# Second experts: the token transposes issued two experts ahead, their copies ahead of the gate

## The diff under test

On TensorE `tokens_in` is called for expert k + 2 instead of k + 1, and directly behind the product of expert k instead of at the end of the tile. Two calls stand ahead of the loop instead of one. On VectorE `tokens_T` of expert k + 1 comes first in tile k, ahead of `gate` of k, instead of behind `gate_T` of k - 1. Nothing is added to or taken from the work of an expert; the streams of SP, ScalarE and POOL are unchanged.

```diff
                    start=True, stop=True).then_inc(s_hps, 1)
+                if i * RING + k + 2 < E1:
+                    tokens_in(u.shift(2), q)
                 if earlier(i, k, 2):
                     out1(u.shift(-2), q, i, k - 2)
                 if earlier(i, k, 1):
                     if q == 1:
                         over_t(u.shift(-1), i * (RING // 2) + k // 2)
                     glu_t(u.shift(-1), 1 - q)
-                if more:
-                    tokens_in(u.shift(1), 1 - q)
...
-            tokens_in(Unit(TILES0, 0, RING, 0), 0)
+            for k in range(2):
+                tokens_in(Unit(TILES0, 0, RING, k), k)
             ring_rounds(pe, E1, tile1, end1)
...
             def tile1(i, k, more):
                 u = Unit(TILES0, i, RING, k)
+                if more:
+                    tokens_T(u.shift(1), 1 - k % 2)
                 gate(u, k % 2)
                 if earlier(i, k, 2):
                     result1(i, k, 2)
                 if earlier(i, k, 1):
                     gate_T(u.shift(-1), (k - 1) % 2)
-                if more:
-                    tokens_T(u.shift(1), 1 - k % 2)
                 if k % 2 == 1:
                     over_T(i * (RING // 2) + k // 2)
```

## What the kernel has to compute

```
logits = x @ router_w                          # 8192 tokens, 64 experts
top_p, top_i = top_k(softmax(logits), 4)
buf[e, slot] = x[token]                        # up to 128 rows for each expert
h1 = buf[e] @ w1[e]                            # 128 x 128
g  = silu(h1[:, :64]) * h1[:, 64:]
y[e] = g @ w2[e]                               # 128 x 128
out[token] += top_p * y[e, slot]               # added over the token's four picks
```

## The kernel as it stood

| | |
|---|---|
| median of the runs shown | 2547.68 us |
| the profiled execution | 2546.86 us |
| its span, first to last instruction | 2545.1 us |
| TensorE busy, share of the span | 2252.1 us, 88% |
| VectorE busy | 1950.9 us, 77% |
| ScalarE busy | 1633.4 us, 64% |
| POOL busy | 1534.1 us, 60% |
| mean granted clock of TensorE | 0.936 |

### Its profile

The page is one execution under the profiler, slowest core; times in us unless marked ns, Lnnn a source line. Parts: engine busy times, 40 slices in busy tenths (PEclk is TensorE's granted clock), DMA queues, the critical chain, the costliest instruction groups (busy, mean ns, idle before and its releaser), DMA issues. The chain is left out here.

```text
span 2545.1 us, 87868 instructions
## 1 busy us (share of the span) xinstructions
PE 2252.1 (88%) x31528; PEld 1772.2 (70%) x31528; DVE 1950.9 (77%) x6038; ACT 1633.4 (64%) x3410; POOL 1534.1 (60%) x2510
## 2 busy tenths in 40 slices
PE   6999899958878999999999999999999999984755
PEld 5777677737876777777777777777777777763543
DVE  4778788756665788888888888888888888864558
ACT  4656566524544778888787787778788777763210
POOL 1555455543543577777677776776767777654456
PEclk9999999979988999999999999999999999995675
DMA  6333432112210011000000000000000000001247
GB/s 146 94 72 78 61 80 74 44 31 59 55 36 6 5 49 62 32 11 10 8 8 7 7 5 7 6 6 6 6 6 5 6 7 5 4 2 25 59 134 240
DMA packets 147867, 99.61 MB, mean 39 GB/s; under 512 B 47690, under 2 KB 129646, under 8 KB 147054
## 3 DMA queue, kind: packets, MB, share of 16 engines
q1 hardware_dynamic: 130798, 78.24, 12.4%
q0 software_dynamic: 16640, 15.76, 2.1%
HBM read 51.59 MB, written 56.80 MB: 43 GB/s over the span
## 5 line engine op out<-in xcount | busy, mean ns | idle before, releaser
L1267 POOL DMA_INDIRECT xs_d<-xpay,dest x256 | 267.4, 1045 | 138.5 <-issue 133.7
L1688 DVE TENSOR_REDUCE rdx<-core 128x16 f32<-128x1920 f32 (+1 forms) x128 | 282.8, 2209 | 54.3 <-PE core L806 54.2
L1169 POOL TENSOR_SCALAR st_h<-st_h 128x1 f32<-128x1 f32 x192 | 43.9, 229 | 354.7 <-DVE st_h L1366 354.5
L1107 ACT ACTIVATE kbd<-core 128x1024 f32<-128x1024 f32 (+1 forms) x256 | 245.8, 1011 | 8.4 <-PE core L844 8.4
L839 PE MATMUL core<-qT,pTm 32*128 32x128 f32 (+1 forms) x4096 | 194.9, 306 | 0.4 <-ACT nm3T L1093 0.4
L806 PEld LDWEIGHTS core<-pTm,qT 32*128 32x128 f32 x4096 | 125.9, 186 | 97.8 <-ACT qT L1111 93.2
L877 PE MATMUL bank<-li,shared 128*128 128x128 f32 x1024 | 147.2, 288 | 34.6 <-ACT shared L1129 34.4
L839 PEld LDWEIGHTS core<-qT,pTm 32*128 32x128 f32 (+1 forms) x4096 | 162.1, 186 | 19.2 <-issue 10.5
L1129 ACT ACT_TABLE_LOAD x128 | 164.2, 1283 | 2.2
L792 PE MATMUL bank<-yT,wk 128*128 128x128 f32 (+1 forms) x1024 | 146.4, 285 | 19.4 <-DVE denT L1627 17.1
L877 PEld LDWEIGHTS bank<-li,shared 128*128 128x128 f32 x1024 | 125.6, 193 | 50.4 <-ACT shared L1129 46.3
(11 more groups left out here) (243 smaller groups left out, 6986.0 us busy)
## 6 DMA issues: line engine op xcount, KB each, us to landing
c_d<-zeros SPq DMA_DIRECT2D x64, 256.0 KB
big<-c_d SPq DMA_DIRECT2D x64, 256.0 KB
big<-in_w SPq DMA_DIRECT2D x3, 2048.0 KB, 8.7
qT<-xs_d SPq DMA_DIRECT2D x72, 64.0 KB
vS<-xs_d SPq DMA_DIRECT2D x64, 65.0 KB, 1.9
xs_d<-zeros SPq DMA_DIRECT2D x8, 512.0 KB
yb<-y_d SPq DMA_DIRECT2D x64, 64.0 KB, 1.8
xs_d<-xpay,dest POOLq DMA_INDIRECT x256, 2.2
```

The lines of the kernel that those rows point to most:

```text
L1107: af(pTb[0:u.T, 2 * k:2 * k + 2, :], core[0:u.T, 2 * k:2 * k + 2, :], ACT.Exp, scale=SCALE).then_inc(s_pexp, 1)
L1267: g_.indirect_dma_start(out=xs1_d, out_offset=bass.IndirectOffsetOnAxis(ap=dest[:, v.bs, k:k + 1], axis=0), in_=xpay[:, v.bs, k, :], in_of ...
L1688: v_.tensor_reduce(nm_part[0], core[:, :, 0:4 * T].rearrange("p g (c t) -> p g c t", c=4), AX.X, ALU.max, negate=True)
```

## Expected

The prediction took the product's wait for the token copy, tying TensorE and VectorE, as the bound. Stage 105.9 us for 124.96 gains 19.1, with 1.1 at the start 20.2: 2546.86 - 20.2, so 2527 us, range 2514 to 2540.

## On the chip

Change in run time: -0.67%.

The changed kernel takes 2536.20 us (median of 17 runs, 2518.39 to 2544.16) against 2551.54 us (17 runs, 2539.82 to 2571.51): ratio 0.9933, 95% interval 0.9912 to 0.9953. By the ratio that is 17 us less (12 to 22); the forecast was 20.2 us less. The time is inside the range and 9 us above the 2527 us forecast: half of that is the kernel before, whose median over 17 runs is 4.7 us above the execution from which the forecast was counted. The interval lies clear of no change. The profiled execution took 2529.59 us, its span is 2527.9 us.

The account below looks back on a forecast made before the run.

Parts of the forecast that it names:

- What bounds before: In each tile TensorE's product waits for VectorE's token copy, leaving TensorE idle 0.38 to 0.78 us.
- The copy and the engines: Copy first removes that idle time; engine needs then are TensorE 1.55 us at 1.2 GHz, POOL 1.27 us.
- The transpose: Its load wait ahead of `out1` makes a four-expert loop: 6.49 us, 1.62 each at 2.4 GHz; 1.70 taken.
- Start and end: About eight steps run free of the ring at 1.55 us; first scatter 1.1 us earlier; the end stays.
- The sum: Stage from first to last scatter: 55 x 1.70 + 8 x 1.55 = 105.9 us in place of 124.96.
- The fill: Time at the stage's start before the first scatter: that scatter was to come 1.1 us earlier.
- D: Rival: the new load wait ahead of `out1` outgrows the one it replaces as DMAs lengthen: 2567 us, chance 0.05.
- C: Rival: the ring of row slots hardly binds, DMAs at their shortest, 1.50 us a step: 2516 us, chance 0.15.
- E: Rival: the product is not earlier, its TensorE turn held by `out1` and `glu_t`: 2547 us, chance 0.04.
- B: Rival: the ring paces at the low clock, every delay counted whole, 1.90 us a step: 2538 us, chance 0.18.
- Against the rules: Skill rule: denser TensorE work gives 2.4 GHz throughout, 1.62 to 1.81 us; the trace agreed only by half.

Follow-up runs that it names:

- e5: The changed kernel with sixteen slots for the token rows instead of eight: ratio 0.9832 to the kernel before, stage 80.32 us.
- e6: The changed kernel with the transpose of expert k + 2 last in TensorE's tile and sixteen row slots: ratio 0.9801 to the kernel before, stage 80.42 us.
- e7: The kernel before with sixteen slots for the token rows and nothing else: ratio 1.0000, stage 129.84 us.
- e8: The kernel before with one extra unneeded matmul in each tile from the second on: ratio 0.9925, stage 108.82 us.
- e1: The kernel before with only VectorE's order changed, token copy first, transposes left one expert ahead: ratio 1.0083, stage 143.40 us.
- e12: The kernel before with only the token copy moved first, plus an extra matmul in each tile: ratio 0.9960, stage 109.25 us.
- e3: The changed kernel with the transpose of expert k + 2 last in TensorE's tile: ratio 0.9903 to the kernel before, stage 89.40 us.
- e9: The changed kernel with an extra matmul in each tile behind the product: ratio 0.9934 to the kernel before, stage 106.29 us.

## Looking back

### Why the prediction was right

*What bounds before.* Right: the chain through the token copy. In the changed kernel the wait is gone.

*The copy and the engines.* Right that POOL's 1.27 us is the highest floor at the full clock: e5 and e6 sit on it. The 1.55 us for TensorE at 1.2 GHz was not tested alone, since no kernel with the two parts stayed at that clock.

*The transpose.* Right, and the main step: the wait for a load put ahead of `out1` ties four experts into one loop. Its terms: from a scatter to the load behind it 2.30 us in the first pair (2336.85 to 2339.15), 2.33 in the last (2430.26 to 2432.59), on the mean of the 56 pairs 2.48, where 2.55 stood in the sum; landing 1.9 us, as before. That makes 2.48 + 1.9 + 2.04 = 6.42 us, 1.61 for each expert at 2.4 GHz. Measured are 1.67 over the stage and 1.69 over the 60 steps that the loop paces, 101.57 us, so late landings and the stretches at the low clock cost about 0.08 us an expert, where I had allowed 0 to 0.19 and chosen 0.08. The single steps are not 1.6 to 1.8 us as expected but run from 1.27 to 3.26: a late load stops the engines, then they catch up at POOL's pace.

*Start and end.* Mis-sized, without effect on the sum: the first three steps took 1.27, 1.28 and 1.28 us instead of 1.55, and the fourth already waited (2.46 us), so the free run is three steps long and not eight. The loop itself said so: the transpose of expert 8, the first whose load waits for a scatter, stands ahead of `out1` of expert 4. With three steps at 1.28 and 60 at 1.70 the sum would have been 105.8 us, so nothing hung on it. The fill gained 1.3 us instead of 1.1.

*The sum.* 105.9 us for the stage, 105.4 measured.

*Rivals.* D did not come: the DMAs did not get longer at the closer pace. The rule on memory latency under load from the Trainium skill (DMA: Bandwidth & Descriptors, Latency and other measured facts) would by the prediction's estimate have taken the gain away; here the loads' median to landing was 1.9 us at 70 GB/s and 2.0 us in e5 at 91 GB/s, so no run here shows that rise. C needed shorter DMAs; a ring that hardly binds came only when the slots were added. E is excluded by the time and by the waits of `out1` for VectorE's copy, 2.3 us in all. B's fear of the low clock pointed at something that I priced in the wrong place: I looked for the clock in the new order, where it can cost some 6 us, and not in the old one, where it cost 16. The prediction took the old 124.96 us as given, though only 29 steps in it ran near the full clock; a run of the kernel before with more of the fast stretches would have shown a much smaller gain. The size of the gain thus rests on the old order being mostly slow, which nothing in the prediction explains: that part is luck. The only other trace of that order without the extra matmul, e7, was slow too (0.61).

*Against the rules.* "By half" was the right caution. The Trainium skill (TensorE: Matmul & The Clock Gate, Part 1) says that activity releases the low clock. The extra matmul in e8 agrees; e1, with TensorE busy 122.89 of 149.40 us and never above 0.50, does not agree on busy time as the profile counts it. What exactly raised the clock stays open.

### What to carry to other kernels

When an instruction goes ahead in an in-order stream, its wait goes with it: ask what is now queued behind that wait, count how many items of the ring the new loop spans, and divide the loop's time by that number before moving it; a few more slots on top of the reorder (e5, 1.7% less than before in all) can be worth more than the reorder, though alone (e7) they brought nothing. And when the stage shows two clock levels, sum the old order at both: a gain that comes mostly from leaving the low level can be had in other ways, e8 with one unneeded matmul a tile, and it can vanish with them.

### What was not expected

- One unneeded matmul a tile lifted the granted clock of the old order from 0.68 to 0.96 and saved 0.75% of the program.
- Both halves of a good change lose by themselves, 0.8% and 1.5%, more than the whole gains, with the clock at 0.50 throughout. At 0.97 the copy alone (e12) takes as long a stage as the old order at 0.96 (e8).
- The stage begins at very different times: scatter 0 started at 2331.95 us in e3 and at 2355.31 in e8, though nothing ahead of it differs. The spread of the runs of one kernel (2539.82 to 2571.51 before) may come from there; that was not studied. It goes with the mean granted clock of the run: of the 12 runs of the kernel before beside e9 the longest, 2565.11 us, had 0.929 and the shortest, 2538.23 us, 0.945.
- POOL's pace with data always there is even to 0.02 us over 63 steps.
